# Two attention layers: probabilities transposed ahead of the next two heads' scores in even steps

## What was changed

In both layers the call that issues the scores in even steps moves from the head of the step to behind the transposes. An even step was scores, product with v (where due), transposes, granule; it becomes product with v, transposes, scores, granule. Odd steps, all waits and all buffers stay as they are.

```diff
@@ masked_attention, TensorE; the same in wide_attention @@
                 def body(b):
                     for s in range(STEPS):
-                        if b.on(0) and s % 2 == 0:
-                            pair_scores(b, s)
                         exists, r = step(b, s - 5)
...
                                     last = nc.tensor.transpose(ps_pT[:, kt, qt, :],
                                                                probs[:, r % PB, qt, kt * P:(kt + 1) * P], ident[:])
                             last.then_inc(pT_full, 1)
+                        if b.on(0) and s % 2 == 0:
+                            pair_scores(b, s)
                         for place, (slot, m, off, _) in enumerate(granules):
```

## The program it belongs to

```python
score = einsum('bhqd,bhkd->bhqk', q, k) / sqrt(d)   # first layer: + mask
p = softmax(score, axis=-1)
out = einsum('bhqk,bhkd->bhqd', p, v)               # then the output projection
```

## Baseline

| what | value |
|---|---|
| median of 3 runs | 4301.66 us (4290.87 to 4302.56) |
| profiled execution | 4297.95 us, span 4296.2 us |
| PE busy | 3651.6 us (85%) |
| DVE busy | 2763.7 us (64%) |
| ACT busy | 2594.0 us (60%) |
| POOL busy | 1493.2 us (35%) |

### Its profile

The page is one execution under the profiler, slowest core; times in us unless marked ns, Lnnn a source line. Parts: engine busy times, 40 slices in busy tenths (PEclk is TensorE's granted clock), DMA queues, the critical chain, the costliest instruction groups (busy, mean ns, idle before and its releaser), DMA issues. The chain is left out here.

```text
span 4296.2 us, 89341 instructions
## 1 busy us (share of the span) xinstructions
PE 3651.6 (85%) x30924; PEld 3110.9 (72%) x30924; DVE 2763.7 (64%) x7058; ACT 2594.0 (60%) x6648; POOL 1493.2 (35%) x1622
## 2 busy tenths in 40 slices
PE   5988888888888873755999999999999985977988
PEld 4777777777777761334888888888888875977978
DVE  4676777767776755784555555565555545678854
ACT  4666666666666643553666666666666652477765
POOL 3555555555555540001333333333333330000000
PEclk8999999999999986897999999999999996999999
DMA  2010001000010001141000100010001003432333
GB/s 68 16 36 26 26 26 38 26 26 26 28 36 26 21 21 64 39 153 66 26 26 31 33 26 26 27 37 26 26 26 35 24 17 131 156 104 86 121 101 96
DMA packets 178704, 209.23 MB, mean 49 GB/s; under 512 B 13153, under 2 KB 151137, under 8 KB 178274
## 3 DMA queue, kind: packets, MB, share of 16 engines
q1 hardware_dynamic: 178274, 203.68, 14.7%
HBM read 133.37 MB, written 70.25 MB: 47 GB/s over the span
## 5 line engine op out<-in xcount | busy, mean ns | idle before, releaser
L1096 POOL TENSOR_TENSOR a_probs<-a_exps,a_inv_sums 128x512 f32<-128x512 f32 x512 | 535.4, 1046 | 802.9 <-DVE a_inv_sums L1069 798.4
L661 POOL TENSOR_TENSOR a_probs<-a_exps,a_inv_sums 128x512 f32<-128x512 f32 x512 | 538.5, 1052 | 568.6 <-DVE a_inv_sums L634 567.7
L506 ACT ACTIVATE a_exps<-a_scores_masked,a_minus_max 128x256 f32<-128x256 f32 x1024 | 514.5, 506 | 297.1 <-DVE a_minus_max L615 296.0
L974 ACT ACTIVATE a_exps<-a_ps_scores,a_minus_max 128x256 f32<-128x256 f32 x1024 | 480.1, 479 | 182.2 <-DVE a_minus_max L1052 182.2
L615 DVE CUSTOM_DVE_ANT_0 a_scores_masked<-a_ps_scores,a_minus_mask 128x256 f32<-128x256 f32 x1024 | 390.9, 419 | 151.2 <-PE a_ps_scores L406 125.4
L960 ACT COPY a_pT<-a_ps_pT 128x512 f32<-128x512 f32 x512 | 301.8, 589 | 291.5 <-PE a_ps_pT L915 287.0
L492 ACT COPY a_pT<-a_ps_pT 128x512 f32<-128x512 f32 x512 | 296.9, 580 | 243.7 <-PE a_ps_pT L441 243.4
L441 PE MATMUL a_ps_pT<-c_ident,a_probs 128*128 128x128 f32 x2048 | 341.5, 291 | 111.9 <-POOL a_probs L661 68.5
L441 PEld LDWEIGHTS a_ps_pT<-c_ident,a_probs 128*128 128x128 f32 x2048 | 230.7, 146 | 197.2 <-POOL a_probs L661 110.0
L915 PE MATMUL a_ps_pT<-c_ident,a_probs 128*128 128x128 f32 x2048 | 323.1, 280 | 34.5 <-ACT a_pT L960 34.4
L1052 DVE TENSOR_REDUCE a_minus_max<-a_ps_scores 128x2 f32<-128x512 f32 x512 | 344.2, 676 | 4.3 <-PE a_ps_scores L880 3.0
(11 more groups left out here) (328 smaller groups left out, 12406.2 us busy)
## 6 DMA issues: line engine op xcount, KB each, us to landing
a_ctx<-in_ctx SPq DMA_DIRECT2D x64, 256.0 KB, 3.2
x<-a_x_new SPq DMA_DIRECT2D x64, 256.0 KB, 2.1
xn<-a_xn_new SPq DMA_DIRECT2D x64, 256.0 KB, 2.2
f1u_xT_hi<-xT_dram SPq DMA_DIRECT2D x64, 256.0 KB, 2.6
f1u_xT_lo<-xT_dram SPq DMA_DIRECT2D x64, 256.0 KB, 2.9
a_x<-in_x SPq DMA_DIRECT2D x32, 256.0 KB, 3.8
a_x_res<-in_x SPq DMA_DIRECT2D x32, 256.0 KB, 3.0
f0u_xn<-xn SPq DMA_DIRECT2D x16, 512.0 KB, 3.7
```

The source lines that it names most:

```text
L506: nc.scalar.activation(exps[:, s % EB, qt, :], scores_masked[:, s % MB, qt, :], ACT.Exp, bias=minus_max[:, s % SB, qt:qt + 1], scale=-1.0, ...
L661: nc.gpsimd.tensor_tensor(probs[:, r % PB], exps[:, r % EB], inv_sums[:, r % SB, :].unsqueeze(2).broadcast_to([P, TT, S]), ALU.mult).then_ ...
L974: nc.scalar.activation(exps[:, s % EB, qt, :], ps_scores[s % SC][:, qt, :], ACT.Exp, bias=minus_max[:, s % SB, qt:qt + 1], scale=1.0, accu ...
L1096: nc.gpsimd.tensor_tensor(probs[:, r % PB], exps[:, r % EB], inv_sums[:, r % SB, :].unsqueeze(2).broadcast_to([P, TT, S]), ALU.mult).then_ ...
```

## Forecast, written ahead of the run

TensorE was taken to set the wide layer's pace (388.9 of 400 us busy) and, with waits in its own order, the masked layer's (345.2). A fifth of at most 60 us, 13 us, was kept as gain: 4,288 us, range 4,250 to 4,330.

## Measured

Change in run time: +0.57%.

The changed kernel takes 4320.5 us (median of 6 runs, 4314.26 to 4322.01) where the kernel before took 4292.71 us in the same comparison: a ratio of 1.0057, 95% interval 1.0043 to 1.0072. It is slower by 28 us.

The account below looks back on a forecast made before the run.

Parts of the forecast that it names:

- Odd steps lose their wait of 0.33 us: Both layers: odd-step transposes stop waiting for ScalarE's copy of the shared PSUM bank, 0.33 us after a short even step.
- Most of the gain goes back: Before step 14 and in even steps after short products, transposes lose their 0.97 us cover; about a fifth, 13 us, is kept.
- bound of 60 us: Most that removing shared-bank waits could save: 9.5 x 3.8 us in the masked layer plus 6.4 x 3.8 in the wide one.
- The sum is one of waits: Both layers: no instruction or byte is removed, two pieces of TensorE's queue swap in even steps, so only waits change.
- The way to the other side: Masked layer: scores 0.6 us later lengthen VectorE's 24 waits per 400 us, costing 55 us; kernel 4,345 us; slower 0.25.

## Review

### Why the prediction was wrong

The forecast was faster, 4,288 us; measured were 4320.5 us, within the range of 4,250 to 4,330 us and on the other side of before. The main cause is the wide layer. There ScalarE's copy of the PSUM bank that all transposes share comes late, behind exponentials whose scores come late, and PE waits 1.71 us for it in step 6 of each batch, where it waited 0.19 us. That costs 27 us, the largest part of what the layer loses. With the new order in that layer alone the kernel took 4344.33 us against 4292.32 us, while the new order in the masked layer alone took 4272.78 us. The two differences, 52 us lost and 20 us gained, come to 32 us; 28 us were measured for both together.

**Odd steps lose their wait of 0.33 us: right, and paid less than its size.** In the masked layer the waits in steps 3, 5 and 13 went. With only the three even steps ahead of them changed the kernel was 10 us faster, not the 32 us of 3 x 0.33 us x 32 batches: the wait at the head of step 14 grew by 25 us, as the prediction had expected of that stretch in kind, and all waits of PE in the layer together fell by 13 us. With the masked layer changed in all its even steps the kernel gained 20 us, of at most 36 us that the prediction allowed it. That this lies below the bound hides two things that the prediction did not look at. From the third batch on the layer became 41 to 46 us shorter, more than the bound, because waits for the probabilities and for the hidden layer went too (66.0 to 3.5 us, 59.9 to 17.4 us). Its first two batches became 17 to 24 us longer, with more waiting for the shared bank (6.2 to 15.8 us) and a granted clock of 0.73 in place of 0.82 to 0.93.

**"Most of the gain goes back" in even steps: the failed step, mis-sized in the wide layer.** Scores that cover the gap from even to odd transposes no longer cover the one from odd to even. The prediction let this gap take back at most what the other gives, and kept a fifth of its bound of 60 us as a gain. It did not follow what later scores do to ScalarE's queue. In wide step 4 the exponentials used to start 1.18 us after the transposes, held by the copy of those transposes alone; with scores behind the transposes they start 2.33 us after them. The next copy stands behind them, and the transposes of step 6, with little work ahead of them, wait for it: 1.71 us instead of 0.19 us. From step 5 to step 7 the time rose from 6.30 to 7.15 us, 27 us in 32 batches. Removed on the other side was 0.33 us in step 5, 11 us. That step 4 sets the wait in step 6 is shown by two runs: with step 6 alone put back to scores first, its transposes still started 2.74 us behind those of step 5, as with the new order throughout (2.17 us before); with steps 4, 6 and 14 put back the wait was 0.19 us again.

**"The sum is one of waits": the other failed step.** In the wide layer a part of the loss has no wait in it. With the new order in the wide layer's steps 0, 2, 8, 10 and 12 alone the kernel took 16 us more, although PE's waits there fell from 52.6 to 45.2 us. In steps 8, 12 and 0, which have a product with v, the time grew by about 0.2 us without idle time (step 7 to 9: 8.06 to 8.26 us), in steps 2 and 10, which have none, by only 0.04 us. The rows give the forms: scores use 64 rows of the array (64\*128), the product with v 64 columns (128\*64), transposes and projections all of it (128\*128). In the old order a step with the product with v changes form three times, in the new one four times; a step without it changes twice in both. The Trainium skill, TensorEngine Tiling (Array Packing), section Key Properties, says that a change of tiling mode drains TensorE. This case agrees: the added change comes with 0.16 to 0.20 us in steps 8, 12 and 0, where a projection follows, and with 0.11 us in step 4, where other transposes follow (1.50 us from the one set to the other with the scores between them and 0.49 us before, less the 0.90 us that the scores took ahead of the product with v). How much of this is the change itself, and how much the kind of product next to it, was not tried apart. With the scores between the product with v and the transposes, again three changes, the kernel took 4292.25 us, the time of before.

**The granted clock added to it.** With the new order in the wide layer alone, 8 of the 32 batches of the profiled execution lost another 1.5 us behind the wait in step 6, some 12 us; over such a stretch the granted clock was 0.81, against 1.00 in the others. Before, no batch showed it there. With step 6 back in the old order (wait 0.81 us) the kernel took 4322.98 us, 21 us less than with the wide layer's new order throughout; about 12 of these are the clock, by the two traces.

**The way to the other side: the right suspicion in the wrong place.** The prediction named later scores, at 4,345 us, through VectorE's waits in the masked layer. There those waits grew (31.6 to 47.3 us in 400 us) and the layer got faster. In the wide layer, which it did not price, lateness did the damage, but only past the transposes: with the wide layer's scores behind the product with v, later by 1.95 us and still ahead of the transposes, VectorE's waits rose from 2.8 to 120.7 us at no cost.

For the changed kernel's wide layer the parts are, from its trace: wait in step 6 27 us, clock about 9 us (6 batches), added changes of form in steps 8, 12 and 0 17 us, steps 2, 10 and 14 5 us, less 11 us of step 5: 47 of the 49 us that the layer grew. The added change of step 4 is inside the 11 us.

### What to carry to other kernels

When two pieces of an engine's queue are exchanged, follow each to the next engine that has both of them in its own queue: a result may come later at no cost while something else still holds that queue, and costs in full from the moment it is the last to come. Work moved between two uses of a shared buffer covers one gap and uncovers the other, so compare both gaps step by step, the shortest step first. On TensorE, count the changes of array form in each order as well; here an added one came with 0.1 to 0.2 us that no wait shows. And look at the first batches of a pipeline by themselves: here they gave back 17 to 24 us of what the steady ones gained.

### What the runs showed of the hardware

An added change between full-array matmuls and matmuls on half the rows or columns came with 0.1 to 0.2 us without any idle time in the record (8.06 to 8.26 us over the same work). A wait of 1.71 us in a stretch where TensorE is otherwise busy was followed in 8 of 32 batches by a spell at the lower of its two clock levels (matmuls of 0.41 us in place of 0.28 us), worth about 1.5 us each; with a wait of 0.81 us in the same place a lower clock was seen in the first batch and, behind a wait of 1.14 us, in the last.
